# One of six tiles of squares contracted in three rounded passes instead of in fp32

## The chip, the cores and the metric

The kernel runs on one core of a Trainium2 chip. The metric is the device time of one launch in microseconds (us); lower is better. Three runs of the kernel before gave 2478.63, 2482.67 and 2483.8 us, a median of 2482.67 us.

## What is computed

The reference looks up 39 embedding tables, sends the result through three layers of pairwise products (a compressed interaction network), and ends in a small dense network:

```python
e = jnp.stack([tbl_0[ids[:, 0]], ..., tbl_38[ids[:, 38]]], axis=1)     # 2048 x 39 x 16
...
for idx, (W, b) in enumerate(params):           # three layers, 128 outputs each
    z = jnp.einsum('bhd,bkd,hks->bsd', x0, xk, W) + b[None, :, None]
    z = jax.nn.relu(z)
    if idx != n_layers - 1:
        half = z.shape[1] // 2
        xk = z[:, :half, :]                     # goes on to the next layer
        direct.append(z[:, half:, :])           # goes to the output
    else:
        direct.append(z)
logit = jnp.sum(jnp.concatenate(direct, axis=1), axis=-1)
...
h = jnp.concatenate([z, dense_ctx], axis=1)
h = jnp.maximum(h @ W_top1 + b_top1, 0.0)
h = jnp.maximum(h @ W_top2 + b_top2, 0.0)
y = h @ W_top3
```

In layer 0 both factors are x0, so the products are symmetric: x_i x_j is had from the square of the sum x_i + x_j, and a correction is folded into the weights. There are 39*40/2 = 780 such squares for each column.

## The kernel before

**Tiling.** The batch of 2048 is 16 tiles of 128 rows. A tile has 16 values of d, worked on four at a time: a chunk is 4 x 128 = 512 columns, and there are 64 chunks, four (c = 0 to 3) to a tile. The three inner engines loop over the tiles.

**The steps of a chunk.** A chunk has 20 steps k. Steps 0 to 5 finish layer 1 of chunk c, steps 6 to 9 begin layer 1 of chunk c+1, and steps 10 to 19 are layer 2 of chunk c. In a step VectorE (DVE) multiplies a block of x0, spread over the partitions, by the layer's input (`product`, L764), and TensorE (PE) contracts the 128x1024 product with the weights. The string `KIND = "GVPVGPVGVPVGVGVGVGVP"` says how. In a P step the PE contracts the product in fp32 (`plain`, L919). In a G or V step ScalarE (ACT) rounds it to `Ph` (`round_`, L566), the PE runs two passes over it with the high and the low part of the weights (`high`, L929), and the rest `Pl = P - Ph` is made by GpSimd (POOL) for a G (L422) or by DVE for a V (`low`, L769) and contracted in a third pass (`low`, L939). A V product stands in PSUM in one buffer, so DVE can't make the next V product before it has made this one's rest. DVE issues the product of step k+1 and then the rest of step k.

**Layer 0 runs inside the steps, two chunks ahead.** Of the 780 squares, six full tiles of 128 and a rest of 12 are made. In `SUM_AT` the PE forms the sums of one tile (`sums`, L902), in `SQUARE_AT` ACT squares them into `sq` (`square`, L553; two buffers, t % 2), and in `CONTRACT_AT` the PE contracts the tile of squares in fp32 into `z0_ps` (`contract0`, L907). Tile t = 1 is squared at step 7 and contracted at step 8. The profile records a 128x512 matmul in fp32 as two instructions. The rest of 12 squares is already rounded and contracted as one stacked pass (L909).

**What ties a layer to the next.** At step 8 (`DIRECT1_AT`, `RELU1_AT`) ACT waits until the PE has finished steps 0 to 5, copies the output half of z1 out with its relu (`direct1`, L578), and makes the half that goes on in PSUM (`upper` L569, `lower` L572). DVE needs it at step 10. At steps 2 to 4 the same happens for layer 0 (L575, L569, L572).

**Order.** Every engine's order is written out by hand in its `tile` function: at a step ACT does its relus, then the square, then its rounding, in the order of the code. GpSimd also issues the gathers of the next tile's 39 tables (L416), at the steps that `GATHERS[c]` lists, and folds the outputs (`fold`, L451). SyncE spreads x0 over the partitions.

Of the kernel before, what the change touches and what calls it, by code (L numbers as in the profile page):

```python
# [14 lines left out]
DX = 3 * GAP  # L15
# [31 lines left out]
SQUARE_AT = [6, 7, 10, 12, 14, 16, 18]  # L47
CONTRACT_AT = [6, 8, 10, 12, 14, 16, 19]
REST_AT = 17
DIRECT0_AT, UPPER0_AT, LOWER0_AT, RELU2_AT, DIRECT1_AT, RELU1_AT = 2, 3, 4, 5, 8, 8  # L50
HIGH_AT, FULL_AT, LOW_AT = 15, 17, 18
FOLD0A_AT, FOLD0_AT, FOLD1A_AT, FOLD1_AT = 14, (12, 14, 16, 18), 8, (6, 8, 10, 12)
# [81 lines left out]
def build(nc, ids, tables, x0_dram, sel0_d, inc_d, w0a_d, w0b_d, w1_d, w2_d, b_d, dense_d, wt1_d, wx_d, bt1_d, wt2_d, bt2_d,  # L134
          wt3_d, out):
    ctx = ExitStack()
    with ctx:
# [27 lines left out]
        wh = sb("wh", [128, NS, 2, S], F32R)  # L165
        wl = sb("wl", [128, NS, 2, S], F32R)
        bias = sb("bias", [S, 3])
        dense0 = sb("dense0", [DX, 2 * N], F32R)
        dir0 = sb("dir0", [128, CPT, N])
        dir1 = sb("dir1", [128, CPT - 1, N])  # L170
        feat = sb("feat", [128, 2, BATCH])
# [63 lines left out]
        parts_made = sem("parts_made")  # L235
        weights_made = sem("weights_made")
        incident = sem("incident")
        idx_ready = sem("idx_ready")
        gathered = sem("gathered")
        emb_high = sem("emb_high")  # L240
# [71 lines left out]

            return all_splits - HRING + 1 + FREED[s]

        dense = (dense0[:, :], sel0[0:DX, :])

        def h1_half(w, ring, s, m):

# [81 lines left out]
        def _(pool):  # L400
# [24 lines left out]
            def rest_low(T, chunk):  # L425
                pool.wait_ge(rest_high, T * CPT + chunk + 1)
                pool.wait_ge(rest_square, T * CPT + chunk + 1)
                pool.tensor_tensor(sqx[LOWS, :], rest_sq, sqx[LOWS, :], ALU.subtract).then_inc(rest_ready, 1)  # L428

            def low_emb(T):  # L430
                pool.wait_ge(emb_high, T + 1)
                pool.tensor_tensor(emb2[:, :, 1, :], emb[:, :, :].rearrange("p f d -> p d f"),
                                   emb_h[:, :, :].rearrange("p f d -> p d f"),
                                   ALU.subtract).then_inc(emb_low, 1)
# [44 lines left out]
            def tile(T, ref, fields, first=False, last=False):  # L479

                todo = [list(f) for f in fields]
                for c in range(CPT):
                    for k in range(STEPS):
                        if KIND[k] == "G" and (CPT * ref + c, k) in STEPSET:
                            low(T, ref, c, k)
                        if k == REST_AT and not (last and c >= 2):
                            rest_low(T, c + 2)
                        if (c, k) == NEXT_IDS_AT and todo[2]:
                            next_ids(T + 2)
                        part = min(c, 1) if (c, k) < NEXT_IDS_AT else 2  # L490
                        n = GATHERS[c].count(k) + (first and c == 0 and k in FOLD1_AT)
                        for f in todo[part][:n]:
                            gather(f)
                        todo[part] = todo[part][n:]
                        if c == 0 and not first and k in FOLD1_AT:
                            if k == FOLD1_AT[0]:
                                pool.wait_ge(z2_read, T * CPT)
                            fold1(T - 1, FOLD1_AT.index(k) + 1)
                        if c == 2 and k == FOLD1A_AT:
                            pool.wait_ge(z2_read, T * CPT + 2)  # L500
                            fold1(T, 0)
                        if c == 1 and k == FOLD0A_AT:
                            pool.wait_ge(z0_read, T * CPT + 2)
                            pool.wait_ge(z1_read, T * CPT + 2)
                            fold0(T, 0)
                        if c == CPT - 1 and k in FOLD0_AT:
                            if k == FOLD0_AT[0]:
                                pool.wait_ge(z0_read, T * CPT + CPT)
                                pool.wait_ge(z1_read, T * CPT + CPT)
                            fold0(T, FOLD0_AT.index(k) + 1)  # L510
                        if c == 1 and k == LOW_AT and not last:
                            low_emb(T + 1)
# [16 lines left out]
        def _(act):  # L529
# [2 lines left out]
            act.activation(wh[:, :, :, :], w_st, ACT.Copy).then_inc(parts_made, 1)  # L532
            act.wait_ge(weights_made, 3)
            act.activation(w0x[:, :], w0b_st[0:REST0, FULL0], ACT.Copy).then_inc(parts_made, 1)

            def high_emb(T):

# [80 lines left out]
            def tile(T, ref, first=False, last=False):  # L618
                for c in range(CPT):
                    end = last and c == CPT - 1  # L620
                    no0 = last and c >= 2
                    for k in range(STEPS):
# [17 lines left out]
                            copy_x(T, aux)  # L640
                        if k in SQUARE_AT and not no0:
                            t = SQUARE_AT.index(k)
                            if t < FULL0:
                                square(T, aux + 1 + t, t)
                            else:
# [28 lines left out]
                                lower(1, z1_ps[:, c % 2], xk2_ready)  # L674
                        if KIND[k] != "P" and (CPT * ref + c, k) in STEPSET:
                            round_(T, ref, c, k)
                        if end and k == L1B:

                            act.wait_ge(mlp_in, 3 * 16)
# [55 lines left out]
        def _(dve):  # L735
# [56 lines left out]
            for k in SINGLE_STEPS:  # L792
                q = SPL.index(k)
                dve.tensor_copy(wh[K1:, q, 1, :], wl[K1:, q, 1, :]).then_inc(weights_made, 1)

            def low_weights():
                dve.wait_ge(mlp_high, 1)
                r = slice(2 * GAP, DX)
# [93 lines left out]
        def _(pe):  # L892
# [12 lines left out]
            def contract0(t, bank, start, stop):  # L905
# [4 lines left out]
                if stop:  # L910
                    m.then_inc(squares_done, 1)

            def z_of(c, k):
                return z1_ps[:, c % 2] if k < L1B else z1_ps[:, (c + 1) % 2] if k < L2 else z2_ps

# [87 lines left out]
            def tile(T, ref, first=False, last=False):  # L1003
                late = None
                for c in range(CPT):
                    no0 = last and c >= 2
                    for k in range(STEPS):
# [8 lines left out]
                        if k in CONTRACT_AT and not no0:  # L1016
# [5 lines left out]
                                pe.wait_ge(aux_read, aux + 2 + t)  # L1022
                            else:
                                pe.wait_ge(rest_ready, T * CPT + c + 3)
                            contract0(t, c % 2, opens, t == T0 - 1)
                        if k in SUM_AT and not no0:
                            t = SUM_AT.index(k)
                            pe.wait_ge(aux_read, aux + 1 + t)
# [6 lines left out]
                        late = contract(T, ref, c, k, late)  # L1035
                assert not late

            tile(0, 0, first=True)
            with pe.Fori(1, TILES - 1) as T:
                tile(T, 1)  # L1040
# [100 lines left out]
```

## Time and profile before

| | |
|---|---|
| Median of three runs | 2482.67 us (2478.63 to 2483.8) |
| The profiled execution's own time | 2464.91 us |
| Its span on the core | 2463.1 us |
| TensorE (PE) busy | 2416.9 us, 98% |
| VectorE (DVE) busy | 2226.4 us, 90% |
| GpSimd (POOL) busy | 1947.7 us, 79% |
| ScalarE (ACT) busy | 1731.9 us, 70% |
| Granted TensorE clock | 0.994 of full speed, in the mean |

The span is the time on the core between its first and its last instruction, and the profiled execution's own time is 1.8 us longer. Busy times are those of one execution. A matmul's end in the profile is modelled, and matmuls overlap in it by design; the distance from one matmul's start to the next is what tells how fast they are issued.

### The profile page before, as it was taken

To read this page: it belongs to the slowest core of one execution; us is meant where nothing else is said; L and a number is where in the kernel's file an instruction comes from. 1 tells how busy PE (TensorE), PEld (TensorE's weight loads), DVE (VectorE), ACT (ScalarE), POOL (GpSimd) and SP (SyncE) were. 2 spreads that over 40 slices of the span, in tenths; PEclk is the share of its full clock that TensorE was granted. 3 is DMA by queue.
4 is the path that set the end of the run, shared out by engine and by line. 5 is a ranking of instruction groups with operands and counts; after the bars stand their busy time and mean duration, and the time that the engine had idled before them with its cause. 6 is when DMAs were issued, how large, how long until landed. Compare 5 with 4: busy or idle time off the path is not lost.

```text
span 2463.1 us, 33434 instructions
## 1 busy us (share of the span) xinstructions
PE 2416.9 (98%) x8890; PEld 1646.8 (67%) x8890; DVE 2226.4 (90%) x1898; ACT 1731.9 (70%) x2202; POOL 1947.7 (79%) x1331
## 2 busy tenths in 40 slices
PE   6999999999999999999999999999999999999989
PEld 2566666666666666666666666666666666666656
DVE  1799999999989999999999999899999999999993
ACT  1677777777767777767777776676777777677655
POOL 6888888888878888888888888788887888866550
PEclk9899999999999999999999999999999999999999
DMA  3867766866766866776686677577678667767730
GB/s 76 182 140 157 165 136 140 175 140 136 163 139 128 172 146 137 155 162 139 138 175 139 138 161 158 118 163 154 137 148 174 134 139 168 148 138 150 164 93 1
DMA packets 214716, 352.60 MB, mean 143 GB/s; under 512 B 34382, under 2 KB 47566, under 8 KB 214588
## 3 DMA queue, kind: packets, MB, share of 16 engines
q1 hardware_dynamic: 194717, 347.07, 65.6%
q0 software_dynamic: 19968, 5.15, 2.2%
q8 instruction: 15, 0.25, 0.0%
q14 instruction: 16, 0.13, 0.0%
HBM read 346.97 MB, written 5.12 MB: 143 GB/s over the span
## 4 chain that ended last, share of the span: by engine, by line
PE 58%; POOL 24%; issue 13%; DVE 3%; ACT 1%; DMA 0%; POOLq 0%; SPq 0%; ACTq 0%; DVEq 0%
PE ps L929 22%; PE ps L939 11%; POOL Pl L422 11%; PE ps L919 10%; POOL emb L416 10%; PE ps L907 8%; PE ps L902 3%; POOL dir L451 2%; DVE P L764 1%; POOL sqx L428 1%; DVE ps L764 1%; PE ps L1056 1%; DVE Pl L769 1%; PE ps L895 1%; PE ps L1066 1%
## 5 line engine op out<-in xcount | busy, mean ns | idle before, releaser
L422 POOL TENSOR_TENSOR Pl<-P,Ph 128x1024 fp32r<-128x1024 f32 x448 | 1074.5, 2398 | 277.3 <-ACT Ph L566 268.8
L929 PE MATMUL ps<-Ph,wh 128*128 128x512 f32 x2048 | 965.0, 471 | 9.5 <-ACT Ph L566 9.5
L566 ACT ACTIVATE Ph<-ps 128x1024 fp32r<-128x1024 f32 x576 | 590.3, 1025 | 406.8 <-DVE ps L764 399.2
L764 DVE TENSOR_TENSOR P<-xb,ps 128x1024 f32<-128x1024 f32 x704 | 854.6, 1214 | 5.1 <-DMA xb<-x_dram 5.1
L769 DVE TENSOR_TENSOR Pl<-ps,Ph 128x1024 fp32r<-128x1024 f32 x576 | 705.4, 1225 | 112.8 <-ACT Ph L566 95.3
L929 PE MATMUL ps<-Ph,wl 128*128 128x512 f32 x1920 | 755.5, 394 | 0.0
L939 PE MATMUL ps<-Pl,wh 128*128 128x512 f32 x2048 | 742.4, 444 | 8.4 <-POOL Pl L422 8.4
L416 POOL DMA_INDIRECT emb<-tbl_in,idx x624 | 596.3, 956 | 171.5 <-issue 146.6
L764 DVE TENSOR_TENSOR ps<-xb,ps 128x1024 f32<-128x1024 f32 x576 | 707.0, 1227 | 19.6 <-DMA xb<-x_dram 1.3
L566 ACT ACTIVATE Ph<-P 128x1024 fp32r<-128x1024 f32 x448 | 473.9, 1058 | 186.0 <-DVE P L764 167.6
L939 PEld LDWEIGHTS ps<-Pl,wh 128*128 128x128 f32 x2048 | 384.5, 189 | 200.9 <-issue 117.9
L929 PEld LDWEIGHTS ps<-Ph,wh 128*128 128x128 f32 x2048 | 387.3, 189 | 180.1 <-issue 83.0
L919 PE MATMUL ps<-P,wp 128*128 128x512 f32 x1024 | 481.3, 591 | 0.0
L929 PEld LDWEIGHTS ps<-Ph,wl 128*128 128x128 f32 x1920 | 363.6, 189 | 154.7 <-issue 89.6
L907 PE MATMUL ps<-sq,w 128*128 128x512 f32 x768 | 396.4, 598 | 0.6 <-ACT sq L553 0.6
L919 PEld LDWEIGHTS ps<-P,wp 128*128 128x128 f32 x1024 | 193.5, 189 | 144.4 <-issue 123.5
L553 ACT ACTIVATE sq<-ps 128x512 f32<-128x512 f32 x384 | 223.9, 583 | 15.5 <-PE ps L902 15.5
L902 PE MATMUL ps<-x,sel 78*128 78x512 f32 (+1 forms) x448 | 183.0, 410 | 3.0 <-ACT x L549 2.3
L907 PEld LDWEIGHTS ps<-sq,w 128*128 128x128 f32 x768 | 145.3, 190 | 36.4 <-ACT sq L553 4.0
L451 POOL TENSOR_TENSOR dir<-dir 128x512 f32<-128x512 f32 (+1 forms) x128 | 148.5, 1160 | 5.7 <-ACT dir L581 4.9
L902 PEld LDWEIGHTS ps<-x,sel 78*128 78x128 f32 (+1 forms) x448 | 82.2, 184 | 24.9 <-issue 2.8
L569 ACT ACTIVATE ps<-ps,bias 64x512 f32<-64x512 f32 x126 | 82.2, 652 | 4.1
(94 smaller groups left out, 899.3 us busy)
## 6 DMA issues: line engine op xcount, KB each, us to landing
xb<-x_dram SPq DMA_DIRECT2D x1280, 256.0 KB, 6.8
emb<-tbl_in,idx POOLq DMA_INDIRECT x624
x_dram<-rows SPq DMA_DIRECT2D x64, 78.0 KB
xb<-w_in SPq DMA_DIRECT2D x16, 128.0 KB
xb<-wt_in SPq DMA_DIRECT2D x2, 512.0 KB, 4.7
xb<-dense_in SPq DMA_DIRECT2D x1, 768.0 KB, 5.2
wp<-w_in SPq DMA_DIRECT2D x4, 128.0 KB
xb<-w0a_in SPq DMA_DIRECT2D x1, 448.0 KB
```

What stands on the lines that cost most here:

```text
L416: pool.indirect_dma_start(emb[:, f, :], None, tables[f], bass.IndirectOffsetOnAxis(ap=idx[:, f:f + 1], axis=0))\
L422: pool.tensor_tensor(Pl[:, h_slot(ref, c, k)], P[:, p_slot(ref, c, k)], Ph[:, h_slot(ref, c, k)], ALU.subtract).then_inc(low_pool, 1)
L451: pool.tensor_tensor(o_, x, y, ALU.add).then_inc(done, 1)
L553: act.activation(sq[:, t % 2, :], bank, ACT.Square).then_inc(aux_read, 1)
L566: act.activation(Ph[:, h_slot(ref, c, k)], p, ACT.Copy).then_inc(rounded, 1)
L764: dve.tensor_tensor(p, xb[:, x], xk.unsqueeze(1).broadcast_to([128, 2, N]), ALU.mult)\
L769: dve.tensor_tensor(Pl[:, h_slot(ref, c, k)], p_ps, Ph[:, h_slot(ref, c, k)], ALU.subtract)\
L902: pe.matmul(bank[0:r], sel[:, t, 0:r], x2[:, :], start=True, stop=True)\
L907: m = pe.matmul(z0_ps[:, bank], w0[:, t, :], sq[:, t % 2, :], start=start, stop=stop)
L919: m = pe.matmul(z_of(c, k), wp[:, PLAIN.index(k), j, :], P[:, p_slot(ref, c, k), j, :], start=k in (L1B, L2) and j == 0, stop=stop and j == 1)
L929: pe.matmul(z_of(c, k), w[:, q, j, :], Ph[:, h_slot(ref, c, k), j, :], start=k in (L1B, L2) and i + j == 0, stop=False)
L939: m = pe.matmul(z_of(c, k), wh[:, q, j, :], Pl[:, h_slot(ref, c, k), j, :], start=False, stop=stop and j == 1)
```

## The change

Tile t = 1 of layer 0 (`HALVED = 1`) is taken out of the fp32 path. Before the loop its weights are split once: ACT rounds them into `w0s[:, 0]`, DVE makes the low part `w0s[:, 1]`. In each chunk whose layer 0 runs inside the steps (62 of the 64; the first two chunks still contract all six tiles in fp32), ACT rounds the square tile after the rounding of step 7 into `halves[:, 0]`, and GpSimd makes the low half `halves[:, 1]` at step 9 ahead of the gathers of that step. At step 8 the PE runs two passes over the rounded half (high and low weights) where it ran the fp32 contraction, and at step 13 a third, high weights with the low half. The square of tile 3 goes into the buffer of tile 1, so ACT waits for GpSimd's low half before it, at step 12. The buffer `halves` takes the place of `dense0`, which is only used after the loop.

```diff
+HALVED, HALVED_LOW_AT, HALVED_CONTRACT_AT = 1, 9, 13
...
-        dense0 = sb("dense0", [DX, 2 * N], F32R)
+        w0s = sb("w0s", [R0, 2, S], F32R)
+        halves = sb("halves", [R0, 2, N], F32R)
...
+            def halved(T, chunk):
+                pool.wait_ge(halved_high, T * CPT + chunk - 1)
+                pool.wait_ge(aux_read, T * PER["reads"] + READS * chunk + 2 + HALVED)
+                pool.tensor_tensor(halves[:, 1, :], sq[:, HALVED % 2, :], halves[:, 0, :], ALU.subtract)\
+                    .then_inc(halved_low, 1)
...
+                        if k == HALVED_LOW_AT and not (last and c >= 2):
+                            halved(T, c + 2)
...
+            act.activation(w0s[:, 0], w0[:, HALVED], ACT.Copy).then_inc(w0_high, 1)
...
                             t = SQUARE_AT.index(k)
+                            if t == HALVED + 2:
+                                act.wait_ge(halved_low, T * CPT + c + 1)
...
+                        if k == SQUARE_AT[HALVED] and not no0:
+                            act.wait_ge(aux_read, T * PER["reads"] + READS * (c + 2) + 2 + HALVED)
+                            act.activation(halves[:, 0, :], sq[:, HALVED % 2, :], ACT.Copy).then_inc(halved_high, 1)
...
+            dve.wait_ge(w0_high, 1)
+            dve.tensor_tensor(w0s[:, 1], w0[:, HALVED], w0s[:, 0], ALU.subtract).then_inc(w0_low, 1)
...
+            def halved(bank, w, half):
+                pe.matmul(z0_ps[:, bank], w0s[:, w], halves[:, half], start=False, stop=False)
...
-                            contract0(t, c % 2, opens, t == T0 - 1)
+                            if t == HALVED:
+                                pe.wait_ge(halved_high, T * CPT + c + 1)
+                                halved(c % 2, 0, 0)
+                                halved(c % 2, 1, 0)
+                            else:
+                                contract0(t, c % 2, opens, t == T0 - 1)
+                        if k == HALVED_CONTRACT_AT and not no0:
+                            pe.wait_ge(halved_low, T * CPT + c + 1)
+                            halved(c % 2, 0, 1)
...
+            pe.wait_ge(w0_low, 1)
```

How the change moves instructions shows best at three places.

ScalarE at steps 7 and 8, inside the loop: the square of tile 1, the rounding of step 7, then `direct1` and the two relus of layer 1. Before:

```order
L553 ACTIVATE sq<-ps 128x512 [waits aux_ready]
L561 REGISTER_ALU
L564 REGISTER_ALU [waits products]
L566 ACTIVATE Ph<-P 128x1024 [waits split_done]
L663 REGISTER_ALU
L664 REGISTER_ALU [waits plain_done]
L578 ACTIVATE dir<-ps,bias 64x512 [waits split_done]
L569 ACTIVATE ps<-ps,bias 64x512 [waits z1_read]
L572 ACTIVATE ps<-ps,bias 64x512 [waits xk2_upper]
```

Changed (the lines have moved: L568 is `square`, L581 `round_`, L593 `direct1`):

```order
L568 ACTIVATE sq<-ps 128x512 [waits aux_ready]
L576 REGISTER_ALU
L579 REGISTER_ALU [waits products]
L581 ACTIVATE Ph<-P 128x1024 [waits split_done]
L695 REGISTER_ALU
L696 ACTIVATE halves<-sq 128x512 [waits aux_read]
L680 REGISTER_ALU
L681 REGISTER_ALU [waits plain_done]
L593 ACTIVATE dir0<-ps,bias 64x512 [waits split_done]
L584 ACTIVATE ps<-ps,bias 64x512 [waits z1_read]
L587 ACTIVATE ps<-ps,bias 64x512 [waits xk2_upper]
```

One activation of 128x512 now stands between the rounding of step 7 and `direct1`.

TensorE at step 8. Before, the fp32 contraction of tile 1 and the first passes of the step:

```order
L939 MATMUL ps<-Pl,wh 128x512 [waits low_dve]
L939 MATMUL ps<-Pl,wh 128x512
L907 MATMUL ps<-sq,w 128x512 [waits aux_read]
L929 MATMUL ps<-Ph,wh 128x512 [waits rounded]
L929 MATMUL ps<-Ph,wl 128x512
```

Changed (L965 is the third pass `low`, L937 the new contraction, L955 `high`):

```order
L965 MATMUL ps<-Pl,wh 128x512 [waits low_dve]
L965 MATMUL ps<-Pl,wh 128x512
L937 MATMUL ps<-halves,w0s 128x512 [waits halved_high,aux_read]
L937 MATMUL ps<-halves,w0s 128x512
L955 MATMUL ps<-Ph,wh 128x512 [waits rounded]
L955 MATMUL ps<-Ph,wl 128x512
```

The fp32 matmul became two rounded passes here, and a third L937 that waits for `halved_low` stands further on, ahead of the sums of step 13.

GpSimd in the third chunk of a tile (c = 2), steps 7 to 11. Before:

```order
L422 TENSOR_TENSOR Pl<-P,Ph 128x1024 [waits rounded]
L451 TENSOR_TENSOR dir<-dir 128x512 [waits z2_read]
L416 DMA emb<-tbl_in,idx 128x16 x2
L421 REGISTER_ALU
L422 TENSOR_TENSOR Pl<-P,Ph 128x1024 [waits rounded]
```

Changed (L428 is the low part, L463 the fold, L422 the gather):

```order
L428 TENSOR_TENSOR Pl<-P,Ph 128x1024 [waits rounded]
L463 TENSOR_TENSOR dir<-dir 128x512 [waits z2_read]
L438 REGISTER_ALU [waits halved_high]
L439 TENSOR_TENSOR halves<-sq,halves 128x512 [waits aux_read]
L422 DMA emb<-tbl_in,idx 128x16 x2
L427 REGISTER_ALU
L428 TENSOR_TENSOR Pl<-P,Ph 128x1024 [waits rounded]
```

The subtraction stands ahead of the two gathers and of the low part of step 11.

## Rows read from the trace of the kernel before

**Rows 1.** The page: the span, and each engine's busy time, share and instructions.

```profile
span 2463.1 us, 33434 instructions
...
PE 2416.9 (98%) x8890; PEld 1646.8 (67%) x8890; DVE 2226.4 (90%) x1898; ACT 1731.9 (70%) x2202; POOL 1947.7 (79%) x1331
```

**Rows 2.** Busy time by stretch, one tile's turn: us, then each engine's busy us.

```profile
1225.20:1369.40 144.20, 144.20 (x537) 99.11 (x537) 136.98 (x117) 105.60 (x134) 121.69 (x84) 1.00 0.72 150
```

**Rows 3.** Waits of ACT and DVE, 1200 to 1530 us: total us, times, longest.

```profile
ACT dir L578 <- PE ps L939: 1.8, 7, 0.3
...
DVE Pl L769 <- ACT Ph L566: 11.1, 11, 1.2
```

**Rows 4.** ACT's timeline, `direct1` of four chunks: start, us, idle before it.

```profile
1261.22 0.68 ACT L578 ACTIVATE dir<-ps,bias 64x512 f32<-64x512 f32 x1 [0.27 <-PE ps L939]
...
1297.21 0.68 ACT L578 ACTIVATE dir<-ps,bias 64x512 f32<-64x512 f32 x1 [0.26 <-PE ps L939]
...
1333.42 0.68 ACT L578 ACTIVATE dir<-ps,bias 64x512 f32<-64x512 f32 x1
...
1369.41 0.68 ACT L578 ACTIVATE dir<-ps,bias 64x512 f32<-64x512 f32 x1 [0.26 <-PE ps L939]
```

**Rows 5.** ACT's timeline, steps 6 to 8 of one chunk.

```profile
1222.52 1.02 ACT L566 ACTIVATE Ph<-ps 128x1024 fp32r<-128x1024 f32 x1 [0.93 <-DVE ps L764]
1223.44 0.59 ACT L553 ACTIVATE sq<-ps 128x512 f32<-128x512 f32 x1
1223.91 1.06 ACT L566 ACTIVATE Ph<-P 128x1024 fp32r<-128x1024 f32 x1
1225.22 0.68 ACT L578 ACTIVATE dir<-ps,bias 64x512 f32<-64x512 f32 x1 [0.25 <-PE ps L939]
1225.94 0.65 ACT L569 ACTIVATE ps<-ps,bias 64x512 f32<-64x512 f32 x1
...
1227.30 1.03 ACT L566 ACTIVATE Ph<-ps 128x1024 fp32r<-128x1024 f32 x1
```

**Rows 6.** DVE's timeline: the product of step 6, the rest of step 8, the next chunk's step 6.

```profile
1221.18 1.22 DVE L764 TENSOR_TENSOR ps<-xb,ps 128x1024 f32<-128x1024 f32 x1
...
1228.36 1.22 DVE L769 TENSOR_TENSOR Pl<-ps,Ph 128x1024 fp32r<-128x1024 f32 x1 [1.17 <-ACT Ph L566]
...
1257.16 1.22 DVE L764 TENSOR_TENSOR ps<-xb,ps 128x1024 f32<-128x1024 f32 x1
```

**Rows 7.** PE's timeline, end of step 5 and step 8 of the same chunk.

```profile
1224.15 1.03 PE L939 MATMUL ps<-Pl,wh 128*128 128x512 f32 x2
...
1227.97 0.62 PE L939 MATMUL ps<-Pl,wh 128*128 128x512 f32 x2
1228.42 1.02 PE L907 MATMUL ps<-sq,w 128*128 128x512 f32 x2
1228.88 0.80 PE L929 MATMUL ps<-Ph,wh 128*128 128x512 f32 x1
1229.52 0.40 PE L929 MATMUL ps<-Ph,wl 128*128 128x512 f32 x1
1229.75 0.40 PE L929 MATMUL ps<-Ph,wh 128*128 128x512 f32 x1
```

**Rows 8.** ACT's groups by form: count, busy us, mean ns of one.

```profile
L681 ACT ACTIVATE emb_h<-xb 96x512 fp32r<-96x512 f32 x1 | 0.6, 620 | 0.0
L553 ACT ACTIVATE sq<-ps 128x512 f32<-128x512 f32 x384 | 223.9, 583 | 15.5 <-PE ps L902 15.5
```

**Rows 9.** POOL's groups by form: the 128x512 fold.

```profile
L451 POOL TENSOR_TENSOR dir<-dir 128x512 f32<-128x512 f32 x96 | 124.6, 1298 | 5.3 <-ACT dir L581 4.9
```

**Rows 10.** POOL's timeline, steps 7 to 11 of the third chunk of a tile.

```profile
1334.74 2.40 POOL L422 TENSOR_TENSOR Pl<-P,Ph 128x1024 fp32r<-128x1024 f32 x1
1337.10 1.27 POOL L451 TENSOR_TENSOR dir<-dir 128x512 f32<-128x512 f32 x1
1338.53 0.96 POOL L416 DMA_INDIRECT emb<-tbl_in,idx  x1 [0.16 <-issue]
...
1341.41 2.40 POOL L422 TENSOR_TENSOR Pl<-P,Ph 128x1024 fp32r<-128x1024 f32 x1 [0.67 <-ACT Ph L566]
```

More of the change, by code:

```diff
@@ L237, in build @@
         incident = sem("incident")
+        w0_high = sem("w0_high")
+        w0_low = sem("w0_low")
+        halved_high = sem("halved_high")
+        halved_low = sem("halved_low")
         idx_ready = sem("idx_ready")
@@ L313, in ring_left @@
             return all_splits - HRING + 1 + FREED[s]
-        dense = (dense0[:, :], sel0[0:DX, :])
+        dense = (halves[0:DX, :, :].rearrange("p a n -> p (a n)"), sel0[0:DX, :])
         def h1_half(w, ring, s, m):
```

## The prediction

> **What bounds the kernel now.** I read the busy times first. PE is busy 98% of the span, DVE 90%, the others less [rows 1]. That names PE, but it doesn't say how near the second bound is, so I took one tile's turn, four chunks: 144.20 us, in which PE is busy the whole time, DVE 136.98, POOL 121.69 and ACT 105.60 [rows 2]. The view of waits, for 1200 to 1530 us, has no entry for PE that waits. It has two that matter here: ACT waits seven times, 0.3 us at most, for PE before `direct1`, and DVE waits eleven times, 1.2 us at most, for ACT's rounding [rows 3].
>
> Then I followed the order inside one chunk. `direct1` comes every 36.0 us (1225.22, 1261.22, 1297.21), once in a tile 36.21 (1333.42), then 35.99 (1369.41): 144.19 us for a tile [rows 4, 5]. In each ACT had been idle before it, 0.25, 0.27, 0.26 and 0.26 us by the rows, for PE's last pass of step 5, whose second matmul ends at 1224.15 + 1.03 = 1225.18 [rows 5, 7]. For the one at 1333.42, whose row has no bracket, I take 0.15, from the roundings before it. So PE paces the kernel, and it does it at this one place: it hands z1 over, and ACT and DVE follow.
>
> **How far behind PE the next bound is.** ACT and DVE form a ring of their own. DVE's product of step 6 ends at 1222.40 [rows 6]. ACT rounds it at 1222.52, squares tile 1 at 1223.44, rounds step 7 at 1223.91 to 1224.97, does `direct1` at 1225.22, two relus of which the first is at 1225.94, and rounds step 8 from 1227.30 to 1228.33 [rows 5]. DVE has waited 1.17 us for it and makes the rest of step 8 at 1228.36; from there to the product of step 6 of the next chunk, 1257.16, its rows follow one another without an idle bracket [rows 6]. So a longer way from step 6 to step 8 on ACT makes DVE's turn longer by as much. Without PE's wait this ring would turn faster, by the idle time before `direct1` less the 0.03 us or so that stand between two such activations anyway (1225.22 + 0.68 = 1225.90, next start 1225.94, both rounded). Over a tile that is 0.24 + 0.23 + 0.12 + 0.23 = 0.82 us, so the ring's own turn is 144.19 - 0.82 = **143.37 us**. PE is ahead as the bound by 0.82 us in 144.
>
> **The change, part by part.**
>
> *PE.* An fp32 matmul of 128x512 takes 1229.52 - 1228.42 = 1.10 us together with the one rounded pass behind it; a rounded pass takes 1229.75 - 1229.52 = 0.23 us; the fp32 one is then 0.87 [rows 7]. Three rounded passes are 0.69. PE saves 0.18 us a chunk: its own turn becomes 144.19 - 4 x 0.18 = 143.47 us a tile. If nothing else moved, 62 x 0.18 = 11 us would go. The Trainium skill (FP8 and Floating Point Precision, TensorE Precision Notes) says that true fp32 is four passes through the array; three of four would save a quarter, 0.22 us, and 62 of those 13 us. The rows decide, as the rounded pass here isn't 0.21 but 0.23.
>
> *ACT.* It gets one activation of 128x512 from SBUF to a rounded output, in 62 chunks. The nearest row is the rounding of 96x512, 620 ns; the square of the same size, out of PSUM, is 583 [rows 8]. An activation of 128 partitions starts 0.10 before the one ahead has ended (1222.52 + 1.02 = 1223.54, next start 1223.44) [rows 5]. So it takes 0.62 - 0.10 = **0.52 us** of ACT's order; 0.48 if it costs what the square does, 0.65 if neither end overlaps. It stands behind the rounding of step 7 and ahead of `direct1`, which is inside the ring. `direct1` could come at 1224.97 - 0.10 + 0.62 + 0.03 = 1225.52 and not at 1225.22. PE's wait hides 0.22 of it, and nothing hides the rest. The ring's turn becomes 143.37 + 4 x 0.52 = **145.45 us**.
>
> *The sum.* The larger of 143.47 (PE) and 145.45 (ring) sets the pace: 145.45 - 144.19 = 1.26 us more a tile, 0.32 a chunk, and 62 x 0.32 = **+20 us**. PE's 11 us turn into waiting: 145.45 - 143.47 = 2.0 us idle a tile, at step 8's rounding. That one comes to PE with little to spare today: ready at 1228.33, PE starts on it at 1228.88 [rows 5, 7].
>
> The Trainium skill (ScalarE: Activation LUTs, What ACT_TABLE_LOAD costs) says that back-to-back ACTIVATEs overlap by about 93 ns, with 186 + 0.833 N ns for one without a bias pointer, an estimate of 612 ns here. The row of 620 agrees. Were the overlap had before `direct1` too, it would come at about 1225.40, 0.18 us late, and the sum would be 62 x 0.18 = +11 us. The rows of this case show 0.03 between the activations of 64 partitions, not an overlap.
>
> *POOL.* One more subtraction of 128x512 a chunk, 1.30 us by the fold [rows 9]. A tile has 144.20 - 121.69 = 22.5 us of idle POOL time for 5.2 [rows 2]. The tightest place is the third chunk: fold to 1338.37, now the subtraction to 1339.7, then two gathers that end at 1342.0, and the low part of step 11 starts about 0.6 us later than 1341.41 [rows 10]. With the ring itself 0.4 late there, only some 0.2 of it is new. PE reads that low part five passes later. I cost it at nothing; the cover is the idle time before step 11, and if it were gone, a POOL that is late by the whole 0.6 would cost at most 15.5 tiles x 0.6 = 9 us.
>
> *The new waits.* ACT waits at step 12 for POOL's low half, before the square of tile 3, with the rounding of step 12 queued behind. The low half is made by 1339.7 in the tightest chunk; the square comes 7.8 us after `direct1`, at 1341.2. 1.5 us to spare, cost nothing. PE waits at step 8 for the rounded half, which is there at 1225.5, and needs it at 1228.42 [rows 7]. The third pass at step 13 is later still.
>
> *Once.* Splitting 128x128 of weights is one short instruction each on ACT and DVE; ACT's is in its wait for the first gathers, DVE's is 0.2 us at most. The first two chunks and the dense network at the end are unchanged.
>
> **Rivals.**
>
> 1. *PE stays the bound, faster.* The ring would have to have room for 0.52 us that I don't see, or the rounding would have to cost under 0.03. Then 11 us go: 2454 us profiled, 2472 as a median. For it: PE is at 100% of the tile [rows 2] and ACT only at 73%. Against it: DVE's 1.17 us of waiting is right behind this place [rows 6], and idle ACT time elsewhere is waiting for DVE. It decides at 0.20 us a chunk: if the rounding costs the ring less than that, the kernel is faster.
> 2. *It evens out.* The ring loses about 0.22 us a chunk, just what PE's wait hid: a change of -3 to +4 us. It needs the activation at under 0.30 us; 583 and 620 speak against it.
> 3. *Overlap before `direct1`*, as above: +11 us, 2494.
> 4. *POOL too.* It is late in the third chunk and the ring waits at step 12: +20 and up to 9 more, 2512.
> 5. *The 62 activations don't overlap at all*, 0.65 each: 62 x (0.65 - 0.20) = +28 us, 2511.
>
> **How the numbers follow.** The profiled execution took 2464.91 us, and the sum is made against that: 2464.9 + 20 = 2485. The median of the runs stands 17.8 us above it; what that is made of the trace doesn't say, and I keep it as it is: 2482.7 + 20 = **2503 us**. A run of this kernel can be told from no change from about 0.2%, 5 us, on.
>
> Chances: my forecast 0.53, overlap 0.12, POOL or no overlap 0.15 together, evens out 0.08, PE stays the bound 0.12. Slower by over 0.2%: 0.80. Within: 0.08. Faster: 0.12. The range goes from 2484, below the overlap case with the runs' own spread of 5 us and the upper edge of the even case, to 2516, above the two dear cases; it leaves out the faster case and most of the even one.
>
> **What would show it.** In the changed profile, `direct1` should come every 36.3 us or so, with no idle time before it for PE. The new activation should be 0.6 us, and DVE's wait for step 8's rounding should grow from 1.17 to about 1.47 us. PE should wait about 0.5 us a chunk for ACT, first at step 8, and its busy share should fall to about 97%. The new matmuls should be 0.23 us apart. The forecast is wrong if `direct1` still waits for PE and comes every 35.8 us; then the ring had room. It is wrong in another way if ACT stops before the square of tile 3 at step 12, or PE stops at L937.

## The result, and the profile after

| | before | changed |
|---|---|---|
| Median of four runs each | 2482.13 us (2478.63 to 2483.8) | 2554.57 us (2551.95 to 2556.98) |
| The profiled execution's own time | 2464.91 us | 2551.95 us |
| Its span | 2463.1 us | 2550.1 us |

The changed kernel takes 1.0293 of the time of the one before, with an interval of 1.028 to 1.0306. That is 72 us more. The prediction was 2503 us with a range to 2516, so the sign was right and the size was not: 52 us more than forecast.

The page of the changed kernel, beside [rows 1]:

```profile
span 2550.1 us, 33869 instructions
PE 2442.7 (96%) x8952; PEld 1660.6 (65%) x8952; DVE 2226.2 (87%) x1899; ACT 1764.9 (69%) x2265; POOL 2032.4 (80%) x1393
q14 instruction: 84, 0.68, 0.1%
POOL 34%; issue 27%; PE 22%; DVE 11%; ACT 5%; SPq 1%; POOLq 0%; DMA 0%; ACTq 0%; DVEq 0%
```

No engine got much more work: ACT 33 us and POOL 85 us, as the new instructions say, and PE's busy time is 26 us longer though it has less to do (see its clock below). The time is in waits. The chain's 27% of "issue", time in which an engine waited for nothing that the profile shows, is no clue to them, though before had 13%: a_pad80 below, which loses the stops, has 27% as well. The line to stop at is the queue that carries instructions: 84 transfers, 0.68 MB, so 8 KB each. For before the same row counts 16, as the table further down has it.

Where ACT waits for "issue", in the view of waits over the whole span, and whom it holds up:

```profile
ACT Ph L581 <- issue: 90.9, 14, 7.3
PE ps L955 <- ACT Ph L581: 51.5, 27, 4.1
```

In order of time the fourteen are one wait of 0.91 us, at 2036 us, and thirteen stops of 6.55 to 7.28 us, 6.9 on average, all ahead of the same line. PE waits 51.5 us for that line's output (12.4 in a_pad80 below). ACT's loop runs over 14 tiles, so it returns to its head thirteen times. ACT round the first stop (start us, us, line and operation, idle time before it and its releaser):

```profile
391.34 0.57 ACT L573 ACTIVATE rows<-ps 12x512 f32<-12x512 f32 x1
392.44 1.03 ACT L581 ACTIVATE Ph<-ps 128x1024 fp32r<-128x1024 f32 x1 [0.53 <-DVE ps L784]
400.06 1.06 ACT L581 ACTIVATE Ph<-P 128x1024 fp32r<-128x1024 f32 x1 [6.59 <-issue]
401.03 1.01 ACT L581 ACTIVATE Ph<-ps 128x1024 fp32r<-128x1024 f32 x1
```

This is the turn of the loop: the last rounding of one tile, then the first of the next. The product that the rounding at 400.06 reads is DVE's of 394.65, done by 395.86. DVE makes two more behind it, until 398.13, and then has to wait too:

```profile
394.65 1.21 DVE L784 TENSOR_TENSOR P<-xb,ps 128x1024 f32<-128x1024 f32 x1
395.78 1.22 DVE L784 TENSOR_TENSOR ps<-xb,ps 128x1024 f32<-128x1024 f32 x1
396.91 1.22 DVE L784 TENSOR_TENSOR P<-xb,ps 128x1024 f32<-128x1024 f32 x1
```

So ACT would have been idle from 393.47 to 395.86 in any case, and the other 4.2 us are lost. PE runs out of work behind it:

```profile
397.75 0.60 PE L918 MATMUL ps<-ident,emb 128*78 128x128 f32 x4
401.17 0.50 PE L955 MATMUL ps<-Ph,wh 128*128 128x512 f32 x1 [2.82 <-ACT Ph L581]
```

Behind the stop PE is slower for a while. The granted clock is the third number from the end: 0.50 (1.2 GHz) from 402 to 405 us, after PE had been idle for 2.82 us, and full again at 406:

```profile
402.00:405.00 3.00, 3.00 (x8) 2.11 (x7) 2.90 (x3) 2.89 (x6) 2.55 (x3) 0.50 0.20 45
406.00:409.00 3.00, 3.00 (x13) 2.13 (x12) 3.00 (x3) 2.40 (x4) 2.52 (x2) 1.00 0.05 6
```

Twelve of the thirteen stops have such a stretch behind them. This is a part of what a stop costs; how large a part is told under b_pad20.

The place that the prediction was about looks as it said, three chunks in four. ACT round `direct1`, beside [rows 4, 5], and the next `direct1` of the tile:

```profile
1202.30 0.59 ACT L568 ACTIVATE sq<-ps 128x512 f32<-128x512 f32 x1
1202.77 1.06 ACT L581 ACTIVATE Ph<-P 128x1024 fp32r<-128x1024 f32 x1
1203.72 0.63 ACT L696 ACTIVATE halves<-sq 128x512 fp32r<-128x512 f32 x1
1204.38 0.69 ACT L593 ACTIVATE dir<-ps,bias 64x512 f32<-64x512 f32 x1
...
1241.02 0.69 ACT L593 ACTIVATE dir<-ps,bias 64x512 f32<-64x512 f32 x1
...
1277.33 0.68 ACT L593 ACTIVATE dir<-ps,bias 64x512 f32<-64x512 f32 x1
...
1317.76 0.68 ACT L593 ACTIVATE dir<-ps,bias 64x512 f32<-64x512 f32 x1
```

`direct1` has lost its bracket: it no longer waits for PE. The rounding takes 0.63 us. The chunks take 36.64, 36.31 and then 40.43 us; the third distance has the turn of the loop in it.

### The profile page after: what moved, and what is told of

The parts are those of the page before. It is cut to its first block, busy times and chain, and to the rows that moved or that the text cites. A ratio compares the mean times of both kernels' runs of the same rounds, so it can differ in the third digit from the quotient of the medians.

```text
span 2550.1 us, 33869 instructions
## 1 busy us (share of the span) xinstructions
PE 2442.7 (96%) x8952; PEld 1660.6 (65%) x8952; DVE 2226.2 (87%) x1899; ACT 1764.9 (69%) x2265; POOL 2032.4 (80%) x1393
## 4 chain that ended last, share of the span: by engine, by line
POOL 34%; issue 27%; PE 22%; DVE 11%; ACT 5%; SPq 1%; POOLq 0%; DMA 0%; ACTq 0%; DVEq 0%
POOL Pl L428 14%; POOL emb L422 12%; PE ps L955 7%; PE ps L945 4%; DVE ps L784 4%; DVE Pl L789 4%; PE ps L965 4%; POOL dir L463 3%; DVE P L784 3%; ACT Ph L581 3%; PE ps L930 2%; POOL sqx L434 2%; PE ps L995 1%; POOL halves L439 1%; PE ps L1091 1%
## 5 line engine op out<-in xcount | busy, mean ns | idle before, releaser
L428 POOL TENSOR_TENSOR Pl<-P,Ph 128x1024 fp32r<-128x1024 f32 x448 | 1078.6, 2408 | 285.4 <-ACT Ph L581 273.0
L955 PE MATMUL ps<-Ph,wh 128*128 128x512 f32 x2048 | 950.2, 464 | 53.3 <-ACT Ph L581 51.5
L581 ACT ACTIVATE Ph<-ps 128x1024 fp32r<-128x1024 f32 x576 | 590.9, 1026 | 403.1 <-DVE ps L784 391.2
L955 PE MATMUL ps<-Ph,wl 128*128 128x512 f32 x1920 | 760.9, 396 | 0.0
L965 PE MATMUL ps<-Pl,wh 128*128 128x512 f32 x2048 | 747.4, 446 | 7.5 <-POOL Pl L428 7.3
L422 POOL DMA_INDIRECT emb<-tbl_in,idx x624 | 598.5, 959 | 165.2 <-issue 142.6
L581 ACT ACTIVATE Ph<-P 128x1024 fp32r<-128x1024 f32 x448 | 473.4, 1057 | 245.4 <-DVE P L784 112.8
L955 PEld LDWEIGHTS ps<-Ph,wh 128*128 128x128 f32 x2048 | 389.7, 190 | 231.3 <-ACT Ph L581 87.1
L965 PEld LDWEIGHTS ps<-Pl,wh 128*128 128x128 f32 x2048 | 386.0, 190 | 206.9 <-issue 117.7
L955 PEld LDWEIGHTS ps<-Ph,wl 128*128 128x128 f32 x1920 | 365.3, 190 | 139.2 <-issue 74.7
L930 PE MATMUL ps<-sq,w 128*128 128x512 f32 x644 | 330.6, 595 | 1.7 <-ACT sq L568 1.4
L568 ACT ACTIVATE sq<-ps 128x512 f32<-128x512 f32 x384 | 224.8, 586 | 13.5 <-PE ps L925 7.9
L463 POOL TENSOR_TENSOR dir<-dir 128x512 f32<-128x512 f32 (+1 forms) x128 | 148.4, 1159 | 5.6 <-ACT dir L596 4.9
L930 PEld LDWEIGHTS ps<-sq,w 128*128 128x128 f32 x644 | 121.2, 189 | 31.6 <-ACT sq L568 4.3
```

Of the source, the lines that this page charges most:

```text
L422: pool.indirect_dma_start(emb[:, f, :], None, tables[f], bass.IndirectOffsetOnAxis(ap=idx[:, f:f + 1], axis=0))\
L428: pool.tensor_tensor(Pl[:, h_slot(ref, c, k)], P[:, p_slot(ref, c, k)], Ph[:, h_slot(ref, c, k)], ALU.subtract).then_inc(low_pool, 1)
L463: pool.tensor_tensor(o_, x, y, ALU.add).then_inc(done, 1)
L568: act.activation(sq[:, t % 2, :], bank, ACT.Square).then_inc(aux_read, 1)
L581: act.activation(Ph[:, h_slot(ref, c, k)], p, ACT.Copy).then_inc(rounded, 1)
L930: m = pe.matmul(z0_ps[:, bank], w0[:, t, :], sq[:, t % 2, :], start=start, stop=stop)
```

## Experiments

ScalarE's program, counted in the built kernels, is what most of the runs vary. A "block" below is 128 instructions, which is what an 8192-byte transfer holds at 64 bytes each. The transfers are the profile's.

| kernel | loop starts at instruction | its length | instruction transfers | time |
|---|---|---|---|---|
| before | 246 | 318 | 16 | 2482.13 |
| changed | 255 | 326 | 84 | 2554.57 |
| b_pad20 | 266 | 318 | 82 | 2532.01 |
| b_pad148 | 394 | 318 | 83 | 2533.31 |
| a_pad80 | 335 | 326 | 18 | 2500.83 |
| b_dummy1 | 330 | 326 | 18 | 2496.63 |
| b_dummy2 | 334 | 330 | 17 | 2529.70 |
| c_move | 335 | 326 | 18 | 2478.50 |

The times are medians, and the runs stem from several sets.

**Theory A**: two causes that add, the ring's 20 us of the prediction, and some 50 us because ScalarE fetches its loop anew in each turn, depending on where the loop lies. **Rival B**: the changed kernel's own waits and work (the wait at step 12, GpSimd's half, the third pass) make the stop. Each run of this section has the kernel before beside it on the same chip. Its medians were 2480.21 us (a_pad80, b_pad20, b_dummy1, c_move), 2481.78 (b_dummy2, a_nopool, b_warm, d_best) and 2480.61 (b_pad148, b_warm2, d_warm2).

### a_pad80: the changed kernel, its loop elsewhere

```diff
+            for _ in range(80):
+                act.sem_inc(padding, 1)
             act.wait_ge(gathered, 16 * NF)
             act.activation(emb_h[:, :, D0], emb[:, :, D0], ACT.Copy).then_inc(first_high, 1)
```

Eighty increments of a semaphore that nobody waits for, on ACT, once and ahead of its loop. No work is added in the loop. Ahead of it they cost nothing either: ACT's first activation behind them comes at 63.22 us where it came at 56.31, but the one that waits for the first transposes comes at 76.40, no later than the 77.39 of the changed kernel.

> The changed kernel with 80 semaphore increments added to ScalarE ahead of its first wait for the gathers, where it idles some 30 us; nothing inside the loop moves, but the loop's instructions lie 80 places further on. Theory A (ScalarE's code is fetched again at each turn of its loop, because the loop of 326 instructions as it lies spans one code block more than stays on the chip): the 7 us stop at the loop's end goes, the five instruction transfers in each turn go, every chunk takes 36.1 to 36.5 us, and the time is 2497 to 2508 us, some 50 below the change. Rival B (the stop belongs to the new waits between ScalarE and GpSimd, or to GpSimd's longer loop): nothing moves, 2550 to 2558 us.

Measured: 2500.83 us (2498.69 to 2502.06), 1.0083 of before [1.0066, 1.01]. The same code, moved by 80 instructions, is 53.7 us faster than the changed kernel, or 51.8 us when each is set against the kernel before of its own set (72.4 and 20.6 us over it). Its page:

```profile
q14 instruction: 18, 0.15, 0.0%
```

The transfers can also be counted in one turn of the loop. From 530 to 680 us the changed kernel has five, and a_pad80 none:

```profile
q14 instruction: 5, 0.04, 0.1%
```

What is left is +20.6 us against 2480.21, where the prediction had +20. One tile of it, `direct1` to `direct1` four chunks later, PE's share of it, and DVE at step 8:

```profile
1215.33 0.68 ACT L594 ACTIVATE dir<-ps,bias 64x512 f32<-64x512 f32 x1
...
1360.89 0.69 ACT L594 ACTIVATE dir<-ps,bias 64x512 f32<-64x512 f32 x1
```

```profile
1215.30:1360.90 145.60, 145.09 (x542) 99.19 (x541) 136.93 (x117) 107.80 (x140) 127.08 (x88) 1.00 0.70 148
```

```profile
1218.46 1.23 DVE L792 TENSOR_TENSOR Pl<-ps,Ph 128x1024 fp32r<-128x1024 f32 x1 [1.47 <-ACT Ph L582]
```

That is 145.56 us a tile where 145.45 was forecast, and DVE's wait is 1.47 us as forecast; before it was 1.17 [rows 6].

### b_pad20 and b_pad148: the kernel before, its loop elsewhere

The same edit in the kernel before, with 20 and with 148 increments.

> The kernel before with 20 such increments ahead of the loop, no other edit. Theory A: its loop of 318 instructions is pushed over the same edge; five instruction transfers a turn, one chunk in four 4 to 5 us longer, 14 turns: 2540 to 2555 us. Rival B: no change, 2478 to 2486 us.

Measured: 2532.01 us (2528.45 to 2532.86), 1.0205 [1.0188, 1.0222]. So 52 us come with nothing of the change in the kernel. That is 8 us below the range expected for A, 2540 to 2555, as a stop costs 4.0 us here (51.8 / 13), and far above B's. ACT stops at the same turn of the loop:

```profile
q14 instruction: 82, 0.67, 0.1%
```

```profile
398.87 1.06 ACT L567 ACTIVATE Ph<-P 128x1024 fp32r<-128x1024 f32 x1 [7.06 <-issue]
```

This rules B out for the 52 us, and shows the loop's part of A by itself. It also allows an estimate of what the low clock is worth. Seven of this run's thirteen stops have the 0.50 behind them, as at 400 to 403 us, and six don't, as at 851 to 855 us. Leaving out the turn with the longer distance of 153.86 us, six turns that begin with the low clock take 148.56 to 149.37 us from stop to stop and five that don't 147.63 to 148.34. By these rows it would be about 1 us where it comes; no run separates it, but the larger part of a stop's price is there without it.

The run leaves open how large a block is, which the next one was for.

> The kernel before with 148 increments ahead of ScalarE's loop, to tell the size of a code block. The profile shows instruction transfers of 8192 bytes, 128 instructions of 64. If a loop stays on the chip when it spans three blocks of 128, this placing (20 places beyond that of before, modulo 128, as in b_pad20) makes it span four: 2525 to 2540 us and five transfers a turn. If it stays when it spans two blocks of 256, this placing leaves it in two: 2480 to 2490 us and none.

Measured, two runs: 2533.04 and 2533.57 us, 1.0213 [1.0192, 1.0233], with the stops and the transfers of b_pad20:

```profile
q14 instruction: 83, 0.68, 0.1%
```

```profile
400.15 1.06 ACT L567 ACTIVATE Ph<-P 128x1024 fp32r<-128x1024 f32 x1 [7.10 <-issue]
```

148 is 20 + 128. A shift by 128 more changes nothing, as it would if the pattern repeats every 128 instructions, in agreement with the transfers' size. All eight positions of the table fit one rule: if the first instruction counted lies 60 to 76 into a block, the loops of the three kernels with over 80 transfers reach into four blocks and those of the others into three. That offset was fitted to these runs and is not measured by itself. With 84 - 18 = 66 transfers more and 13 returns to the head of the loop, it is 5 a turn over the whole span too.

The Trainium skill says that an engine's instructions come in blocks of 16 KiB, 256 instructions, of which two are held (Advanced Engine Details and Errata, ISA Cache), and that a taken branch to a target outside of them stalls (Runtime: NRT & Kernel Launch, Instruction fetch mechanics). The stall at the branch is what the traces show. The size is not: with blocks of 256, a loop of 318 lies in two of them from all but some 60 of 256 starting points, so b_pad20 and b_pad148, 128 apart, couldn't both be slow. Nor do these runs show the edge for another engine: a tile of PE has 537 matmuls and as many weight loads [rows 2], more than ACT's 318 instructions, and in the trace of before no instruction transfer starts between 381 and 2128 us.

### b_dummy1 and b_dummy2: the price of a rounding in the ring

One rounding of 128x512 that nobody reads, put into the kernel before where the change puts its own, and then a second one (the last line of the diff is b_dummy2's alone; both have the 80 increments, and `halves` in the place of `dense0` as in the change).

```diff
+                        if k == 7 and not no0:
+                            act.wait_ge(aux_read, T * PER["reads"] + READS * (c + 2) + 3)
+                            act.activation(halves[:, 0, :], sq[:, 1, :], ACT.Copy)
+                            act.activation(halves[:, 1, :], sq[:, 1, :], ACT.Copy)
```

> The kernel before with one rounding of 128x512 that nobody reads on ScalarE between the rounding of step 7 and direct1, and 80 increments ahead of the loop so that the code lies well; PE and GpSimd as before. Ring theory: direct1 0.3 us later in each chunk, 62 x 0.32 = +20 us, 2497 to 2508 us, the same as the changed kernel so laid. Rival (the cost comes from the third pass and GpSimd's subtraction): no change, 2478 to 2486 us.

Measured: 2496.63 us (2495.84 to 2498.06), 1.0068 [1.0051, 1.0085], 16.4 us over before. It is 0.4 us below the range expected.

```profile
1213.34 0.68 ACT L579 ACTIVATE dir<-ps,bias 64x512 f32<-64x512 f32 x1
...
1322.12 0.68 ACT L579 ACTIVATE dir<-ps,bias 64x512 f32<-64x512 f32 x1
...
1358.68 0.68 ACT L579 ACTIVATE dir<-ps,bias 64x512 f32<-64x512 f32 x1
```

A tile takes 145.34 us. PE's work is that of before here, so the slower pace is ACT's rounding alone. It is 0.22 us less than the 145.56 of a_pad80, so some 3 us (0.22 x 15.5 tiles) of the 20.6 belong to the rest of the change.

> b_dummy1 with two such roundings instead of one, the second behind the first. Ring theory: nothing hides the second, so it costs its whole length in ScalarE's order, 0.52 us x 62 = 32 us more than b_dummy1: 2525 to 2532 us. Rival (there is slack that the first did not use up): under 2515 us.

Measured: 2529.7 us (2527.04 to 2530.35), 1.0198 [1.0181, 1.0215]; 33 us over b_dummy1, which is 0.53 us for each of 62 chunks (31.5 us and 0.51 with each against its own before). The same can be read from three chunks of the trace:

```profile
1229.38 0.68 ACT L579 ACTIVATE dir<-ps,bias 64x512 f32<-64x512 f32 x1
...
1339.76 0.68 ACT L579 ACTIVATE dir<-ps,bias 64x512 f32<-64x512 f32 x1
```

(1339.76 - 1229.38) / 3 = 36.79 us a chunk, against (1322.12 - 1213.34) / 3 = 36.26 in b_dummy1. The first rounding costs 16 us and the second twice that, because the first has PE's wait of about 0.2 us a chunk to fill and the second has nothing. That is the shape of the prediction's sum.

### a_nopool: without the low half

The diff takes out of a_pad80 GpSimd's subtraction, ACT's wait at step 12 and PE's third pass:

```diff
-                        if k == HALVED_LOW_AT and not (last and c >= 2):
-                            halved(T, c + 2)
...
-                            if t == HALVED + 2:
-                                act.wait_ge(halved_low, T * CPT + c + 1)
...
-                        if k == HALVED_CONTRACT_AT and not no0:
-                            pe.wait_ge(halved_low, T * CPT + c + 1)
-                            halved(c % 2, 0, 1)
```

> a_pad80 without GpSimd's low half, without ScalarE's wait for it and without the third pass (the low half of tile 1's squares is left out of the result). Ring theory: the ring is the bound and none of the three is in it, so 2496 to 2502 us. Rival (GpSimd's 1.3 us a chunk or the wait at step 12 is part of the cost): 2485 us or less.

Measured: 2498.75 us (2498.08 to 2499.21), 1.0073 [1.0056, 1.0089]. It is 17.0 us over its own before where a_pad80 is 20.6 over its own, and the two intervals overlap; 14 us of PE work (62 passes of 0.23) went with it. So GpSimd's 80 us, the wait and the pass cost at most the 3 us or so that b_dummy1 left to them, near the nothing that was costed.

### c_move: the rounding outside the ring

Tile 2 is halved and not tile 1, and its rounding stands at step 10, ahead of that step's `round_`. There ACT waits for DVE anyway. With the 80 increments.

```diff
-HALVED, HALVED_LOW_AT, HALVED_CONTRACT_AT = 1, 9, 13
+HALVED, HALVED_LOW_AT, HALVED_CONTRACT_AT = 2, 10, 13
...
+                        if k == SQUARE_AT[HALVED] and not no0:
+                            act.wait_ge(aux_read, T * PER["reads"] + READS * (c + 2) + 2 + HALVED)
+                            act.activation(halves[:, 0, :], sq[:, HALVED % 2, :], ACT.Copy).then_inc(halved_high, 1)
                         if KIND[k] != "P" and (CPT * ref + c, k) in STEPSET:
                             round_(T, ref, c, k)
```

The same block behind `round_` is taken out.

> The changed kernel with tile 2 halved in place of tile 1: its rounding stands behind the square of step 10 and ahead of the rounding of step 10, where ScalarE waits 2 us for DVE; GpSimd's low half at step 10, third pass still at step 13; 80 increments ahead of the loop. Ring theory: the rounding is outside the ring, which keeps 143.4 us a tile, PE's own turn is 143.5, so PE's 0.18 us a chunk is won: 2468 to 2476 us. Rival (any added rounding slows ScalarE's order, wherever it stands): 2497 to 2508 us.

Measured: 2478.5 us (2474.71 to 2480.77, ten runs), 0.9994 [0.9984, 1.0003]. It takes away all of the 20 us, and misses the rest of what was expected. The rounding is in idle time now:

```profile
1210.33 0.59 ACT L569 ACTIVATE sq<-ps 128x512 f32<-128x512 f32 x1
1210.95 0.63 ACT L697 ACTIVATE halves<-sq 128x512 fp32r<-128x512 f32 x1
1212.99 1.02 ACT L582 ACTIVATE Ph<-ps 128x1024 fp32r<-128x1024 f32 x1 [1.41 <-DVE ps L787]
```

and PE is the bound again, busy the whole tile:

```profile
1207.30:1351.20 143.90, 143.90 (x541) 99.80 (x541) 136.85 (x117) 108.15 (x138) 126.96 (x88) 1.00 0.72 150
```

A tile takes 143.89 us (`direct1` at 1207.34 and at 1351.23), 0.30 less than the 144.19 of before, or 0.08 a chunk. The prediction gave PE 0.18 a chunk. The passes themselves:

```profile
1215.19 0.63 PE L940 MATMUL ps<-halves,w0s 128*128 128x512 f32 x2
1215.65 0.39 PE L958 MATMUL ps<-Ph,wh 128*128 128x512 f32 x1
```

Two of them in 1215.65 - 1215.19 = 0.46 us, and with the third 0.694 in the mean, where the fp32 contraction had 0.857. That saves 0.16. The other half of it, 0.08 us, goes to the passes behind, some of which take 5 to 10 ns more each; why they are slower these runs don't show. Over 62 chunks 0.08 is 5 us. The median shows 2 of them, with an interval from 4 less to 1 more; where the others go these runs don't settle.

### b_warm, b_warm2: the 17.8 us that the prediction kept

The profiled execution of before was 17.8 us faster than the median. All ten other profiles of kernels with the same warm-up, the changed kernel's among them, have the first transposes of the embeddings 17 to 20 us later than it, behind PE's 76 warm-up matmuls. Theory: the warm-up's loop is held up at its branch, as ACT's is. The edit writes the loop out.

```diff
-            with pe.Fori(0, WARM // 2):
+            for _ in range(WARM // 2):
                 for i in range(2):
...
```

> The kernel before with PE's 38 warm-up matmuls written out instead of in a loop of 19 turns. The first transposes of the profiled kernel before came at 57.4 us, those of the four later profiles at 75.8 to 76.8 us, behind gaps of 0.4 to 2.9 us between warm-up matmuls. Theory: those gaps belong to the loop's turns and are what the unprofiled runs of before also have; written out, the transposes come at 57 us and the time is 2461 to 2467 us. Rival: the gaps have another cause, 2478 to 2483 us.

Measured: 2479.51 us (2476.47 to 2482.8, ten runs), 0.9995 [0.9985, 1.0005]. The theory falls. PE of the kernel before, in its one fast profile, and then of b_warm:

```profile
22.77 33.02 PE L969 MATMUL ps<-wp 128*128 128x512 f32 x76
57.37 0.60 PE L895 MATMUL ps<-ident,emb 128*78 128x128 f32 x4 [1.58 <-DVE emb L785]
```

```profile
22.57 18.65 PE L969 MATMUL ps<-wp 128*128 128x512 f32 x42
...
48.28 1.01 PE L969 MATMUL ps<-wp 128*128 128x512 f32 x1 [1.79 <-issue]
51.08 1.01 PE L969 MATMUL ps<-wp 128*128 128x512 f32 x1 [1.79 <-issue]
...
60.89 13.53 PE L969 MATMUL ps<-wp 128*128 128x512 f32 x27 [0.39 <-issue]
74.25 0.60 PE L895 MATMUL ps<-ident,emb 128*78 128x128 f32 x4
```

After 18.65 us without a gap PE starts one matmul in 2.8 us until 60.9, and then goes on as before. Branch or no branch, it is the same. The granted clock (the third number from the end) is full in the first stretch of b_warm and 0.59 in the second:

```profile
22.00:40.00 18.00, 18.00 (x43) 8.11 (x43) 0.62 (x2) 0.73 (x2) 13.68 (x15) 1.00 0.08 7
40.00:61.00 21.00, 7.99 (x11) 2.22 (x9) 4.01 (x4) 1.18 (x3) 13.24 (x13) 0.59 0.06 5
```

So the second theory was that the dense warm-up is itself what is held back. The next run makes it nearly nothing.

```diff
-WARM = 38
+WARM = 2
```

> The kernel before with 2 warm-up matmuls instead of 38. In b_warm they ran without a gap from 22.6 to 41 us, and then one every 2.8 us with 1.8 us of nothing between until 61 us, at a granted clock of 0.59; the first transposes came at 74.3 us. Theory: PE is held back after 18 us of dense fp32 work, so without it the transposes start when their data is there, at 57 us, first at the low clock: 2462 to 2470 us. Rival: the warm clock at the start is worth as much as is lost, 2476 to 2486 us.

Measured: 2464.33 us (2461.84 to 2466.61), 0.9933 [0.9916, 0.9949], 16.3 us less.

```profile
22.68 2.37 PE L969 MATMUL ps<-wp 128*128 128x512 f32 x4
57.48 1.05 PE L895 MATMUL ps<-ident,emb 128*78 128x128 f32 x4 [32.42 <-DVE emb L785]
```

PE now waits for the embeddings and starts on them at 57.48, as in the fast profile of before. That the warm-up causes the delay is shown; what holds it back is not.

### d_best and d_warm2: the parts together

d_best is c_move with the 80 increments ahead of ACT's first wait for weights and the warm-up written out; d_warm2 is d_best with `WARM = 2`.

> c_move with the warm-up written out and the 80 increments put ahead of ScalarE's first wait for the weights. If the two parts add, 2478.5 - 18 = 2460 us, and with the 6 us that the increments cost ahead of the gathers hidden, 2454 to 2462 us. If the warm-up theory is wrong, 2474 to 2480 us.

Measured: 2476.41 us (2473.26 to 2478.9, ten runs), 0.9979 [0.9969, 0.9989]. The expectation fell with b_warm's, as most of it was the time of the warm-up. What is left, 5 us, and the 2 of c_move can't be told apart by their intervals.

> d_best with 2 warm-up matmuls instead of 38. If the parts add: 2476 - 15 = 2456 to 2464 us. Rival as for b_warm2: 2472 to 2480 us.

Measured: 2460.76 us (2459.08 to 2463.15), 0.9922 [0.9905, 0.9938]. It beats both kernels: 20 us under the one before, 94 under the changed one. 16.3 of the 20 are the warm-up's. The other 3.6 us, which d_warm2 has over b_warm2 of the same set, are what the change is worth where it costs nothing. They are near the 5 us of PE's saving, but the runs of the two overlap (2459.08 to 2463.15 and 2461.84 to 2466.61), so they aren't shown beyond the noise.

## Why the prediction was wrong in size

- *The failed step: the sum has no term for the fetching of ACT's loop.* The paragraph **Once** counts the new instruction ahead of the loop as one short instruction, and **ACT** prices the new ones in the loop by their time on the engine and the waits around them. The length and place of the code stood at nothing without a reason, in the sum and in all five rivals. The change puts 9 instructions ahead of ACT's loop and 8 into it; the loop then lies over one block more, and each return to its head fetches part of it anew: thirteen stops of 6.9 us, and PE waits 51.5 us for ACT's rounding against 12.4 in a_pad80. a_pad80 takes that away (-51.8 us, each kernel against its own before), b_pad20 makes it without the change (+51.8).
- *The sign.* It was forecast from the ring, and a_pad80 bears that out by itself. But the ring is 20 of the 72 us; the larger cause, which has the same sign, was not foreseen.
- *The ring's turn, 145.45 us a tile, +20 us.* Right: 145.56 in a_pad80, +20.6, of which b_dummy1 shows 16.4 for the rounding alone. The rounding takes 0.63 us, and a further one costs 0.51 to 0.53 a chunk (b_dummy2), where 0.52 was taken.
- *No overlap ahead of `direct1`.* Right: the rounding starts at 1203.72 and `direct1` at 1204.38, 0.66 later, with the rounding 0.63 long. Rival 3 falls. The 93 ns that the Trainium skill gives for back-to-back activations (ScalarE: Activation LUTs, What ACT_TABLE_LOAD costs) are not had at this pair; they are one place earlier, where 1202.77 + 1.06 = 1203.83 ends 0.11 after the next start.
- *PE saves 0.18 us a chunk.* Too much: c_move shows 0.16 for the three passes and 0.08 for the chunk. By four passes to three (the Trainium skill, FP8 and Floating Point Precision, TensorE Precision Notes) it would have been 0.22. The term didn't enter the sum, but rival 1 would have been worth some 5 us, not 11.
- *PE turns to waiting, 2.0 us a tile, first at step 8.* The size was near and the row another. In a_pad80 PE's matmuls are busy 145.09 of 145.60 us, and it is its weight loads that wait, for the tile of 1215 to 1361 us:

```profile
PEld ps L958 <- ACT Ph L582: 2.4, 7, 0.6
```

  A tile of before has 0.7 us there. A busy time near 100% doesn't exclude that PE is held up.
- *POOL, the wait at step 12, the third pass: nothing.* Near enough: 3 us or so, by b_dummy1 and a_nopool.
- *The median stands 17.8 us above the profile, kept as it is.* The sum was right to keep it, and the trace did have it, though only beside another one: the profiled execution lacked the hold-back of the warm-up.

## What to carry to other kernels

Count instructions as well as microseconds: where ScalarE loops over a long body (318 to 330 instructions here; for other engines no run shows it), a few instructions more, even ahead of the loop, can decide whether the body is fetched once or in each turn. The number of transfers on the instruction queue tells it at a glance, and some cheap instructions ahead of the loop test it without touching the work. And where two engines pace a kernel within 0.6%, an operation's place decides more than its length: the same rounding costs 16 us in the ring between steps 6 and 8 (b_dummy1) and nothing that the runs show three steps later (c_move).

## What the runs showed that I had not expected

- Transfers of 8 KB on an instruction queue (q14), a pattern that fits a repeat every 128 instructions, and a stop of 6.4 to 7.3 us at each turn of ScalarE's loop where it doesn't fit. A loop of 330 instructions fits at one place (b_dummy2, 17 transfers), one of 318 doesn't at another (b_pad20, 82).
- A stop of 6.9 us on average costs the kernel 51.8 / 13 = 4.0 us, with a low TensorE clock behind most of them in the changed kernel. Some 2.4 of the 6.9 are idle time that ACT has at that place anyway, and PE has a little work left (it is idle for 2.82 us behind ACT's 6.59).
- The warm-up's matmuls that run without a gap for 18.65 us from 22.57 on are followed by 20 us in which one starts every 2.8 us, at a granted clock of 0.59. Of the eleven profiles with the warm-up one doesn't have this. Leaving them out gains 16.3 us in the median.
